# 64-row products of two neighbouring heads issued in turn into two banks

**Profiler page.** How to read it: one execution, slowest core, us unless ns; L and a number is a source line. 1 busy time by engine, 2 the same in 40 slices (tenths; PEclk the granted TensorE clock), 3 DMA queues, 4 the chain that set the end, 5 groups by cost and what they waited for, 6 DMA issues and landing times. The chain is left out here.

```text
span 402.6 us, 8802 instructions
## 1 busy us (share of the span) xinstructions
PE 366.3 (91%) x2697; PEld 336.9 (84%) x2697; DVE 300.5 (75%) x937; ACT 195.6 (49%) x594; POOL 181.6 (45%) x227
## 2 busy tenths in 40 slices
PE   6799997898999999999999999999999977558991
PEld 6687787786999999999999999999999876458991
DVE  4989764446767787977978878778798887734884
ACT  2756653235445543545346444464355719106950
POOL 2978550025145162461632615426245786410365
PEclk9999999899999999999999999999999999869997
DMA  7906000100000000000000019400000000006111
GB/s 175 363 31 204 10 2 9 34 0 2 0 2 13 20 25 15 14 13 26 13 13 13 13 49 350 176 10 18 13 5 15 18 5 13 19 21 214 46 62 39
DMA packets 19097, 20.95 MB, mean 52 GB/s; under 512 B 2698, under 2 KB 17453, under 8 KB 18943
## 3 DMA queue, kind: packets, MB, share of 16 engines
q1 hardware_dynamic: 16447, 16.64, 13.1%
q0 software_dynamic: 1536, 2.90, 2.1%
q10 hardware_dynamic: 1088, 1.07, 0.8%
HBM read 13.48 MB, written 8.45 MB: 54 GB/s over the span
## 5 line engine op out<-in xcount | busy, mean ns | idle before, releaser
L947 ACT ACTIVATE P<-ps,sm 128x154 f32<-128x154 f32 x120 | 44.9, 399 | 42.6 <-DVE sm L1169 42.6
L1052 POOL TENSOR_TENSOR sm<-sm,mhalf 128x1 f32<-128x1 f32 x16 | 8.8, 551 | 111.8 <-DVE sm L1207 111.8
L970 ACT ACTIVATE Pr<-ps,sm 128x1024 f32<-128x1024 f32 x16 | 17.9, 1116 | 63.5 <-DVE sm L1242 63.5
L720 PE MATMUL ps<-VWh,P2Th 128*128 (+3 forms) x150 | 43.1, 288 | 0.8 <-DVE P2Tl L1139 0.8
L720 PE MATMUL ps<-VWh,P2Tl 128*128 (+3 forms) x150 | 42.4, 283 | 0.0
L720 PE MATMUL ps<-VWl,P2Th 128*128 (+3 forms) x150 | 42.2, 282 | 0.0
L720 PE MATMUL ps<-Vh,PTh 128*128 (+1 forms) x128 | 37.4, 292 | 1.0 <-DVE PTl L1128 1.0
L720 PE MATMUL ps<-Vh,PTl 128*128 (+1 forms) x128 | 36.2, 283 | 0.0
L720 PE MATMUL ps<-Vl,PTh 128*128 (+1 forms) x128 | 36.1, 282 | 0.0
L720 PE MATMUL ps<-KWh,xnTh 128*128 (+2 forms) x96 | 34.8, 363 | 0.3 <-DVE xnTl L1266 0.3
L720 PE MATMUL ps<-KWl,xnTh 128*128 (+2 forms) x96 | 33.5, 349 | 0.0
(11 more groups left out here) (256 smaller groups left out, 1227.4 us busy)
## 6 DMA issues: line engine op xcount, KB each, us to landing
slots<-init SPq DMA_DIRECT2D x16, 130.0 KB, 2.5
xr<-in_x SPq DMA_DIRECT2D x4, 512.0 KB, 8.8
W1raw<-in_L_ffn_W SPq DMA_DIRECT2D x2, 1024.0 KB, 8.5
W2raw<-in_L_ffn_W SPq DMA_DIRECT2D x2, 1024.0 KB, 10.8
out_rows<-rec SPq DMA_DIRECT2D x14, 128.0 KB, 1.7
rec<-slots SPq DMA_DIRECT2D x4, 260.0 KB, 5.7
rec<-slots ACTq DMA_DIRECT2D x4, 260.0 KB, 5.6
wkv<-in_L_xattn_Wkv SPq DMA_DIRECT2D x2, 512.0 KB, 7.8
```

The lines of the kernel that those rows point to most:

```text
L720: return nc.tensor.matmul(o, a, b, start=first, stop=last)
L947: last = a(p2_of(t)[0][:, n * M:(n + 1) * M], bank(5 + g)[:, o:o + M], ACT.Exp, bias=nb2[:, n:n + 1], scale=P2SC, accum_out=ss2[:, n:n + 1])
L970: a(Pr[:], BIG[:, o:o + S], ACT.Exp, bias=nb, scale=PSC, accum_out=ssum).then_inc(Q["p_done"], 1)
L1052: g.tensor_tensor(r1, v1, mhalf[:, 0:1], ALU.pow).then_inc(Q["r1_done"], 1)
```

**Old kernel.**

| | before |
|---|---|
| time, median of 3 | 405.66 us |
| span of the profiled execution | 402.6 us |
| TensorE matmul busy | 366.3 us (91%) |
| TensorE weight load busy | 336.9 us (84%) |
| VectorE busy | 300.5 us (75%) |
| ScalarE busy | 195.6 us (49%) |
| GpSimd busy | 181.6 us (45%) |
| `kw` stage, first product to first `vw` product | 29.96 to 50.22 us |

**Reference program.**

```python
cn = _layer_norm(context, g2, b2)
q = xn @ Wq
kv = cn @ Wkv
k, v = jnp.split(kv, 2, axis=-1)
...
sim = jnp.einsum('bhid,bhjd->bhij', q, k) * scale
```

**Change tried.** The two heads of a pair are now adjacent in the list, for the same half of the rows. One call issues the six matmuls of both units in turn, even head into one bank, odd head into the next. `items` takes two units and then two pieces of tile work. The call waits for both banks at once. Arithmetic and number of matmuls are the same.

```diff
-            units += [("kw", k, h) for h in range(H) for k in range(KB)]
+            units += [("kw", k, h + g) for h in range(0, H, 2) for k in range(KB) for g in range(2)]
...
             while tiles or rest:
-                items += rest[:1] + tiles[:1]
-                tiles, rest = tiles[1:], rest[1:]
+                n = 2 if rest and rest[0][0] == "kw" else 1
+                items += rest[:n] + tiles[:n]
+                tiles, rest = tiles[n:], rest[n:]
...
                     elif kind == "kw":
+
                         _, k, h = q
                         pe.wait_ge(Q["unit_lo"], number[("kv", 3)] + 1)
-                        r, d = slice(64 * (h % 2), 64 * (h % 2) + 64), slice(k * P, (k + 1) * P)
-                        last = product(bank[:, 0:B * M], (wqTh[r, h // 2, d], wqTl[r, h // 2, d]), (kTh[r, h // 2, :], kTl[r, h // 2, :]))
+                        pe.wait_ge(Q["unit_lo"], i - 2)
+                        j, d = h // 2, slice(k * P, (k + 1) * P)
+                        even, odd = slice(0, 64), slice(64, 128)
+                        eb, ob = (ps[:, 4 + n % 4, 0:B * M] for n in (i, i + 1))
+                        nc.tensor.matmul(eb, wqTh[even, j, d], kTh[even, j, :], start=True, stop=False)
+                        nc.tensor.matmul(ob, wqTh[odd, j, d], kTh[odd, j, :], start=True, stop=False)
+                        nc.tensor.matmul(eb, wqTh[even, j, d], kTl[even, j, :], start=False, stop=False)
+                        nc.tensor.matmul(ob, wqTh[odd, j, d], kTl[odd, j, :], start=False, stop=False)
+                        nc.tensor.matmul(eb, wqTl[even, j, d], kTh[even, j, :], start=False, stop=True).then_inc(Q["unit_mm"], 1)
+                        last = nc.tensor.matmul(ob, wqTl[odd, j, d], kTh[odd, j, :], start=False, stop=True)
...
-                    else:
+                    elif q[0] != "kw" or q[2] % 2 == 0:
                         unit(q)
```

**Forecast.** TensorE was taken to bound the kw stage, with VectorE next: 2.8 us down to VectorE's floor plus one microsecond of catching up gave 3.8 us saved. Forecast 401.9 us, range 399.9 to 405.2.

**Outcome.** The edit saved 0.8% of the run time.

| | before | after |
|---|---|---|
| time, median of 9 runs | 405.04 us (402.89 to 409.76) | 401.81 us (400.36 to 403.43) |
| span of the profiled execution | 402.6 us | 399.3 us |
| `kw` stage, first product to first `vw` product | 20.26 us | 16.23 us |
| one period in which TensorE waits for nobody | 2.52 us | 1.71 us |

The ratio after to before is 0.992, with a 95% interval of 0.9896 to 0.9944: a gain of 0.8%, about 3.2 us (2.3 to 4.2 by the interval).

The account below looks back on a forecast made before the run.

Parts of the forecast that it names:

- the floor that VectorE sets: kw stage: VectorE's mean work of 2.17 us a period limits what the stage gives back to 2.8 us.
- the last microsecond: kw stage: VectorE may fall behind by the banks' depth and catch up in the vw stage, one more microsecond.
- That TensorE alone set the pace before: kw stage before the change: TensorE busy through all seven periods, 17.65 of 17.65 us, 2.52 us a period.
- the fewer changes between 64-row and 128-row work: kw stage, TensorE: half of these changes removed, at least 0.20 us in each of eight pairs, 1.6 us in all.
- side by side, with them: kw stage, TensorE: if opposite halves run together, a pair costs 0.62 instead of 1.24 us, 5.0 us in all.
- a little more: kw stage, TensorE: the T or V after a unit restarts late too, so some more may return; no size given.
- GpSimd close behind: kw stage: GpSimd, at 1.91 us a period, follows closely after VectorE as a limit.
- That all behind moves forward: End of kw stage: a barrier with TensorE last, so what is saved there moves everything behind it forward.
- The way to a slower kernel: kw stage: alternating halves restarts the array, 0.25 us a product, about 1.6 us a pair; kernel about 408.5 us.

**Why the prediction was right.**

The forecast was 401.9 us and 401.81 us were measured. That the two agree to 0.1 us is luck: the forecast took 3.8 us off 405.66, the median of three runs, and over nine runs the kernel before has a median of 405.04 and the gain is 3.2 us. The mechanism was right in the main: TensorE saves time of its own, and VectorE cuts what comes through. The size of the saving, the floor that VectorE sets and the reason for the last microsecond were not.

**The main cause.** TensorE was the bound of the stage of the folded key weights, and the change cut its own period from 2.52 to 1.71 us, by two effects of nearly the same size. Products of heads in opposite halves of the array run side by side: with both heads of a pair put into the same half the period was 2.13 us, not 1.71, so this is worth 0.42 us. Fewer changes between 64-row and 128-row work: with the pairs side by side but a transposition put into each, so that a period has four changes as before, it was 2.10 us, so two changes less are worth 0.39 us. Eight periods times 0.81 us make 6.5 us. VectorE then holds TensorE back, and the stage fell by 4.03 us, from 20.26 to 16.23. The medians of the time differ by 3.2 us (2.3 to 4.2 by the interval), which agrees with it.

**Side by side, and the cost of a change.** Two products start 0.00 to 0.01 us apart in opposite halves and 0.14 us apart in one. The Trainium skill, "TensorEngine Tiling (Array Packing)", section "Key Properties", says that different tiles of the array execute in parallel; the trace agrees. Each change between 64-row and 128-row work cost about 0.2 us (0.39 us for two). The same section says that a change of the tiling mode drains the engine; that cost agrees with it, but no run shows what the engine does in that time.

**The bound.** That TensorE alone set the pace before was right: with the LayerNorm statistics of the second sequence left out VectorE had 1.2 us less to do, and the old order's stage stayed at 20.25 us.

**The sizes of the two effects.** The forecast put the fewer changes between 64-row and 128-row work at 1.6 us and side by side, with them, at 5.0 us, "a little more" aside. Here the step was mis-sized: it counted only the 0.20 us lost inside one head's three products per pair, but the transposes or the value projection behind them, and the products behind those, restart late too. So the changes were worth 8 x 0.39 = 3.1 us, side by side alone 8 x 0.42 = 3.4 us, and both 6.5. The time did not show it, because VectorE cut the sum.

**VectorE as the floor.** The forecast let 3.8 us through: 2.8 us down to VectorE's mean work of 2.17 us a period, and one microsecond for VectorE falling behind and catching up later. 4.03 came through. That VectorE holds TensorE is shown: with the statistics of the second sequence left out the stage was 15.25 us, and with GpSimd's additions moved out of VectorE's way as well 14.39 us. But the mean hid unlike periods. After the change the plain ones with statistics took 1.83 to 1.87 us; the one with BATCH_NORM_AGGREGATE and an instruction of VectorE that a GpSimd addition held up took 3.10, the other with BATCH_NORM_AGGREGATE 2.37, the two without statistics 1.71, and the first, which waited for GpSimd, 1.80. And VectorE did not catch up in the next part of the list, as the forecast had it: it had caught up by the last two periods, and the part behind the stage took 18.52 us as against 18.53.

Nor was 2.17 us a fixed floor. The first line is the stage before in the windows view, where VectorE's busy time is 17.25 us; the other two are VectorE's timeline, before for one head's subtraction and after for two:

```profile
29.96:50.22 20.26, 20.25 (x114) 14.81 (x113) 17.25 (x58) 12.59 (x32) 14.62 (x17) 1.00 0.32 106
...
44.83 0.48 DVE L406 TENSOR_TENSOR KWl<-ps,KWh 128x308 fp32r<-128x308 f32 x1 [0.18 <-ACT KWh L378]
...
44.03 0.86 DVE L407 TENSOR_TENSOR KWl<-ps,KWh 128x308 fp32r<-128x308 f32 x2 [0.17 <-ACT KWh L379]
```

After the change VectorE was busy for 15.48 us in the stage, with 57 instructions in place of 58. The subtractions of a pair now run back to back (6.9 us in all, 7.6 before), the instruction that GpSimd held up took 0.84 us and not 1.23, and one subtraction of 0.41 us fell behind the end of the stage: 1.5 of the 1.8 us less. So the forecast's extra microsecond came in for another reason than the one it gave, and that too is luck.

**GpSimd close behind.** Right: with GpSimd's additions moved to later tiles, TensorE waited 0.45 us for a tile that GpSimd had not made.

**That all behind moves forward.** Right for the barrier: the next stage began at 64.79 us, not 68.75, 3.96 us earlier. In the two profiled executions 0.66 us of it are gone at the end, since the next stage went 1.54 us faster and the tail 2.20 us slower, with the granted clock 0.76 against 1.00 in the one's first 7 us and 0.90 against 0.59 in the other's first 12. The old order without the statistics had the clock of 1.00 and a tail of 47.6 us too, and the new order with GpSimd's additions moved had 0.76 and 45.5 us, so this is variation from run to run, not the change.

**The way to a slower kernel** was that each alternation of halves restarts the array, with a step of 0.25 us. It does not occur: in opposite halves the second product has no step at all, and in the same half, in turn into two banks, it is 0.14 us as without alternation.

**What to carry to other kernels.**

Products with 64 rows of contraction are worth pairing across the two halves of the array, into two banks, and also worth putting next to each other: here each of the two steps alone gave half of what TensorE could gain (0.42 and 0.39 us of a 2.52 us period). Before counting such a gain, add up the next engine period by period, not as a mean: a single period in which VectorE had 1.56 us of other work ahead of what TensorE needed cost 1.39 us of the gain. The busy time of that engine is not fixed either: here VectorE's fell by 1.8 us with nearly the same instructions. When variants differ by less than the time varies, read them from the stretch in the trace that they change.

**What the runs showed of the hardware beyond that.**

A VectorE operation on 128 x 4 numbers that normally takes 0.17 us ended just after GpSimd's addition over 128 x 1024 in five runs in which it fell into it, however early it had begun: it was 1.95, 1.56, 1.23, 0.84 and 0.56 us long and ended 0.02 to 0.03 us after the addition each time. In a sixth run it began in the addition's last 0.05 us and took 0.17. The addition and the operation in the kernel before, from the timeline:

```profile
31.11 2.37 POOL L308 TENSOR_TENSOR xr<-xr,bvb 128x1024 f32<-128x1024 f32 x1
...
32.28 1.23 DVE L395 TENSOR_SCALAR xmv<-xmv 128x4 f32<-128x4 f32 x1
```

31.11 + 2.37 = 33.48, and 32.28 + 1.23 = 33.51. With the addition moved to another place the same operation took 0.17 us. VectorE's BATCH_NORM instructions and its subtractions from the banks ran at their usual length beside the same addition. The Trainium skill, "SBUF — State Buffer", section "SBUF: two separate sides", says that VectorE, in some of its modes, and GpSimd share a pair of ports that one of them holds for a whole instruction while the other waits. The five runs agree with that; no run shows the ports or the mode of this operation.

The two effects on TensorE add without overlap: 2.52 - 0.42 - 0.39 = 1.71 us, the period that was measured.
